# Mamba block with ternary FFN: low parts of the decay matrices shared with GpSimd, one FFN product moved, and zero-state work left out of the first and last block

**Profiler page.** One profiled execution on the slowest core, in us unless ns is written; L12 is line 12 of the kernel. 1 busy time (PEld: TensorE's weight loads), 2 busy tenths in 40 slices (PEclk: granted clock), 3 DMA queues, 4 the chain that ended last, 5 costly groups with the idle time before them and its releaser, 6 DMA issues.

```text
span 1639.8 us, 25533 instructions
## 1 busy us (share of the span) xinstructions
PE 1574.9 (96%) x9206; PEld 757.0 (46%) x9206; DVE 1201.3 (73%) x1868; ACT 890.4 (54%) x1848; POOL 531.8 (32%) x502
## 2 busy tenths in 40 slices
PE   6788899999999999999999999999999999999999
PEld 3334444544444444444445444444444444444444
DVE  7877876698566985689746996569955698567972
ACT  6686526565356644466355663646535564456641
POOL 4246673243033421234121431314403243133320
PEclk9899899999999999999999999999999999999999
DMA  7154430142102330133201332023310233002420
GB/s 262 63 175 138 148 108 14 60 106 72 35 27 68 99 93 1 40 84 91 72 7 47 88 86 59 8 59 91 83 46 27 62 94 94 10 27 73 103 58 26
DMA packets 175613, 119.08 MB, mean 73 GB/s; under 512 B 125280, under 2 KB 127072, under 8 KB 175488
## 3 DMA queue, kind: packets, MB, share of 16 engines
q1 hardware_dynamic: 175488, 117.46, 25.3%
HBM read 94.09 MB, written 23.33 MB: 72 GB/s over the span
## 4 chain that ended last, share of the span: by engine, by line
PE 86%; issue 3%; DVE 2%; POOL 2%; ACT 2%; DMA 1%; DVEq 0%; POOLq 0%; SPq 0%; ACTq 0%
PE bank L564 18%; PE bank L674 17%; PE bank L692 9%; PE bank L474 9%; PE bank L647 9%; PE bank L458 9%; PE bank L484 4%; PE bank L596 3%; PE bank L608 2%; PE bank L581 2%; POOL less L1615 1%; PE bank L441 1%; ACT edc L923 1%; PE bank L631 1%; PE bank L496 0%
## 5 line engine op out<-in xcount | busy, mean ns | idle before, releaser
L564 PE MATMUL bank<-wx_hi,arena 128*128 128x512 f16 x1024 | 320.0, 383 | 0.0
L674 PE MATMUL bank<-xt_hi,q 128*128 128x512 f16 x704 | 267.8, 380 | 0.1
L674 PE MATMUL bank<-xt_lo,q 128*128 128x512 f16 x704 | 267.7, 380 | 0.0
L1583 POOL TENSOR_TENSOR xst<-xdt,dst 128x512 f32<-128x512 f32 x64 | 66.8, 1043 | 487.2 <-DVE xdt L1241 487.2
L564 PE MATMUL bank<-wx_lo,arena 128*128 128x512 f16 x512 | 196.1, 383 | 0.0
L692 PE MATMUL bank<-q,arena 128*128 128x512 fp8e4 x704 | 163.7, 381 | 0.0
L923 ACT ACTIVATE edc<-csl,csv 128x128 f32<-128x128 f32 x512 | 155.6, 387 | 0.8 <-DMA csl<-sums 0.8
L564 PEld LDWEIGHTS bank<-wx_hi,arena 128*128 128x128 f16 x1024 | 101.1, 99 | 115.1 <-issue 4.3
L1287 DVE TENSOR_TENSOR edc<-edc,gt 128x512 f32<-128x512 f32 x128 | 129.1, 1048 | 31.4 <-ACT edc L928 31.3
L1604 POOL TENSOR_TENSOR yac<-yac,xs 128x512 f32<-128x512 f32 x64 | 95.4, 1491 | 152.4 <-DVE yac L1308 152.4
L962 ACT CAST arena<-full 128x512 f16<-128x512 f32 x88 | 54.5, 619 | 148.0 <-DVE full L1354 148.0
(11 more groups left out here) (219 smaller groups left out, 3539.5 us busy)
## 6 DMA issues: line engine op xcount, KB each, us to landing
csl<-sums SPq DMA_DIRECT2D x128, 256.0 KB, 3.7
y_squares<-xs SPq DMA_DIRECT2D x56, 256.0 KB, 2.0
yac<-y_squares SPq DMA_DIRECT2D x168, 64.0 KB, 2.5
res<-x SPq DMA_DIRECT2D x32, 256.0 KB, 3.0
out<-res SPq DMA_DIRECT2D x32, 256.0 KB, 2.0
raw<-w_ffn SPq DMA_DIRECT2D x25, 256.0 KB, 2.9
full<-w_ffn SPq DMA_DIRECT2D x17, 256.0 KB, 4.2
yac<-x SPq DMA_DIRECT2D x16, 256.0 KB, 3.7
```

The lines of the kernel that those rows point to most:

```text
L564: i = pe.matmul(banks[0][:], act[:, k, c * P:(c + 1) * P], wt[:, k, hf * half:(hf + 1) * half], start=(n == 1), stop=(n == 3 * ki))
L674: i = pe.matmul(up_bank(m, j)[:], q12[:, j, m, k, :], part[:, k, :], start=(n == 1), stop=(n == 2 * kd))
L1583: pool.tensor_tensor(by_head(xst[:], hd), by_head(xdt[:], hd), heads_over(sml["dst"][:, c, :], hf * hph, hph, hd), ALU.mult).then_inc(S["x ...
```

**Timings so far.**

| what | value |
|---|---|
| median of three runs | 1642.5 us |
| the profiled execution, its own time | 1641.94 us |
| its span in the trace | 1639.8 us |
| TensorE busy | 1574.9 us, 96% |
| VectorE, ScalarE, GpSimd busy | 73%, 54%, 32% |
| granted TensorE clock, mean | 0.99 |
| TensorE busy in 455 to 655 us (one steady block) | 197.75 of 200 us |
| TensorE busy in 0 to 250 us | about 205 of 250 us |

**Task.**

```python
xn = layernorm(x)                                   # x: (2, 2048, 512)
# mamba branch: 16 heads of 64, state 128
x_branch, z = split(xn @ in_proj_w.T)               # 1024 columns each
x_branch = silu(causal_conv4(x_branch) + conv_b)
proj = x_branch @ x_proj_w.T                        # X, dt, B, C
dt = softplus(dt @ dt_proj_w.T + dt_proj_b);  A = -exp(A_log)
Y = ssd(X * dt, A * dt, B, C)                       # Y_diag (within a chunk) + Y_off (from the state)
Y = (Y + X * D) * silu(z)
attn = Y @ out_proj_w.T
# FFN: 512 -> 1408 -> 512, weights quantised to -1, 0, 1 by their mean magnitude
q(w) = clip(round(w / mean|w|), -1, 1)
ffn = (sigmoid(xn @ q(w1).T) * (xn @ q(w2).T)) @ q(w3).T
out = x + attn + ffn
```

**Change tried.** Six things. (1) From block 1 on, GpSimd makes the low part of the second group of decay matrices of each unit, and VectorE only that of the first; the scale is moved into the gram product so that GpSimd's operation is a plain subtraction. (2) From block 1 on, the first FFN up product is issued in unit 1 and no longer in unit 6. (3) In the first block the units 0 to 3, whose state is zero, have no product with the state, no eviction of it, and no decay of the state; their update is written over the state, and the clears of the state are gone. (4) In the last block the units 4 to 7 do not update the state. (5) In the last block the FFN down products of chunks 2 and 3 are made one after the other and no longer together. (6) In the first block the order of the preparation pieces is another, and the last of them comes after the low parts of the normalised rows of the next block.

```diff
@@ names and order
+FEWER = {"off_mm": 4, "yoff": 4, "sd": 4, "y_skip": 4}
+BESIDE_FFN = [2, 2, 2, 2, 2, 2, 2, 1, 3]
-    prep = list(kinds("O M O M O M O M  O M O M O M O M  M M M S M M M B  T M T M T M M M  T M T M T M T S "
-                      "M T M B T M M T  M T M T M M M M  M T S T B T " + "T T " * beside_ffn))
+    prep = list(kinds("O M O M O M O M  O M O M O M O M  M M M S M M M M  M B M T M T M T  M T M T M T S M "
+                      "M T M T B M T M  T M T M T M M M  S T T T T B " + "T " * sum(BESIDE_FFN)))
+        def has_state(b, u):
+            return b > 0 or u >= FEWER["off_mm"]
+        def goes_on(b, u):
+            return b < nb - 1 or u < 4
@@ tensor_program
-            pe.wait_ge(S["cleared"], 9)
+            pe.wait_ge(S["cleared"], 3)
...
-                    before_chunk(b, u)
+                    if has_state(b, u):
+                        before_chunk(b, u)
...
-                    update(b, u)
+                    if goes_on(b, u):
+                        update(b, u)
...
+                    if b and u == 1:
+                        ffn_up(b, 0)
                     if u + 2 < len(units):
                         project_z(b, u + 2)
-                    elif b and u == 6:
-                        ffn_up(b, 0)
...
-                for together in ((0,), (1,), (2, 3)):
+                for together in ((0,), (1,), (2, 3)) if b < nb - 1 else ((0,), (1,), (2,), (3,)):
                     ffn_down(b, together, between)
@@ scalar_program
-                    act.mul(mdc[2 * (u % 2) + g][:, 0, :], edc[g][:], M_SCALE / B_SCALE ** 2).then_inc(S["m_hi"], 1)
+                    act.copy(mdc[2 * (u % 2) + g][:, 0, :], edc[g][:]).then_inc(S["m_hi"], 1)
@@ vector_program
+                if not has_state(b, u):
+                    dve.tensor_scalar(st, banks[6][:], 1.0 / (B_SCALE * XE_SCALE), None,
+                                      ALU.mult).then_inc(S["state"], 1)
+                    return
...
-                for g in range(2):
+                for g in range(2 if b == 0 else 1):
                     md = mdc[2 * (u % 2) + g]
                     dve.wait_ge(S["m_hi"], at(b, "m_hi", 2 * u + g))
-                    dve.scalar_tensor_tensor(out=md[:, 1, :], in0=edc[g][:], scalar=M_SCALE / B_SCALE ** 2,
-                                             in1=md[:, 0, :], op0=ALU.mult,
-                                             op1=ALU.subtract).then_inc(S["m_lo"], 1)
+                    dve.scalar_tensor_tensor(out=md[:, 1, :], in0=edc[g][:], scalar=1.0, in1=md[:, 0, :],
+                                             op0=ALU.mult, op1=ALU.subtract).then_inc(S[f"m_lo{g}"], 1)
...
-                dve.tensor_tensor(gt[:], by_head(banks[3][:], P),
-                                  upp[:].unsqueeze(1).to_broadcast([P, chunks, P]),
-                                  ALU.mult).then_inc(S["gt"], 1)
+                dve.scalar_tensor_tensor(out=gt[:], in0=by_head(banks[3][:], P), scalar=M_SCALE / B_SCALE ** 2,
+                                         in1=upp[:].unsqueeze(1).to_broadcast([P, chunks, P]),
+                                         op0=ALU.mult, op1=ALU.mult).then_inc(S["gt"], 1)
...
+                if b < nb - 1:
+                    turned(b + 1)
+                hid_lo(b, kf - 1)
                 if b == 0:
                     for kind, n in last:
                         prep_second(kind, n)
-                if b < nb - 1:
-                    turned(b + 1)
-                hid_lo(b, kf - 1)
@@ gpsimd_program
+            def decay(b, u):
+                md = mdc[2 * (u % 2) + 1]
+                pool.wait_ge(S["m_hi"], at(b, "m_hi", 2 * u + 1))
+                pool.tensor_tensor(md[:, 1, :], edc[1][:], md[:, 0, :],
+                                   ALU.subtract).then_inc(S["m_lo1"], 1)
...
-            for b in range(batches):
-                pool.memset(state[b][:], 0.0).then_inc(S["cleared"], 1)
-                for part in state_parts[b]:
-                    pool.memset(part[:], 0.0).then_inc(S["cleared"], 1)
...
                     if u + 1 < len(units):
+                        if b:
+                            decay(b, u + 1)
                         project_x(b, u + 1)
```

More of the change, by code:

```diff
@@ L42 @@
               "silu": 8, "s_lo": 8, "gate": 8, "dt_step": 19, "cs_rest": 2, "bt_lo": 1, "ct_lo": 1, "xst_lo": 8, "st_lo": 8, "gt": 1,
-              "xdt": 8, "xdt_lo": 8, "m_mult": 16, "m_lo": 16, "yoff": 8, "y_added": 8, "state": 8,
+              "xdt": 8, "xdt_lo": 8, "m_mult": 16, "m_lo0": 8, "yoff": 8, "y_added": 8, "state": 8,
               "y_gated": 8, "y_blocks": 8, "yt_lo": 8, "attn": 4, "hid_f": 11, "hid_lo": 11, "out_ready": 4}
 POOL_EVENTS = {"rstd_pow": 1, "halo_in": 8, "halo_out": 8, "convadd": 8, "skip": 8, "xe": 8,
-               "sd": 8, "y_skip": 8}
+               "sd": 8, "y_skip": 8, "m_lo1": 8}
 ONCE = ("y_turned", "first_out", "cleared", "win_hi", "win_lo", "z_hi", "z_lo", "bc_hi", "bc_lo", "wx_hi", "wx_lo",
@@ L51 @@
 PER = {**PE_EVENTS, **ACT_EVENTS, **DVE_EVENTS, **POOL_EVENTS}
+FEWER = {"off_mm": 4, "yoff": 4, "sd": 4, "y_skip": 4}
 BESIDE_UNIT = [[2, 2, 2, 2]] * 7 + [[2, 1, 1, 2]]
+BESIDE_FFN = [2, 2, 2, 2, 2, 2, 2, 1, 3]
 FOLLOWING = {(0, 5): 0, (0, 7): 1, (0, 9): 2, (1, 0): 3, (1, 2): 4, (1, 4): 5, (1, 6): 6, (1, 8): 7}
 def at(block, name, n):
-    return block * PER[name] + n + 1
+    return block * PER[name] + n + 1 - FEWER.get(name, 0)
 def mamba_ffn_block(nc, x, w_in, conv_w, conv_b, w_x, w_xdt, w_dt, dt_bias, a_log, d_skip, w_out,
@@ L91, in mamba_ffn_block @@
     n_ff = 3 * pieces_per
-    beside_ffn = kf - 2
+    beside_ffn = len(BESIDE_FFN)
     units = [(c, hf) for c in (0, 2, 1, 3) for hf in range(halves)]
@@ L103, in kinds @@
             count[kind] += 1
-    prep = list(kinds("O M O M O M O M  O M O M O M O M  M M M S M M M B  T M T M T M M M  T M T M T M T S "
-                      "M T M B T M M T  M T M T M M M M  M T S T B T " + "T T " * beside_ffn))
+    prep = list(kinds("O M O M O M O M  O M O M O M O M  M M M S M M M M  M B M T M T M T  M T M T M T S M "
+                      "M T M T B M T M  M T M T M M M M  S T T T T B " + "T " * sum(BESIDE_FFN)))
     assert Counter(kind for kind, _ in prep) == {"mag": n_ff, "wout": ki, "sums": 3, "scales": 3, "tern": n_ff}
     in_units = sum(map(sum, BESIDE_UNIT))
-    assert in_units + 2 * beside_ffn == len(prep)
+    assert in_units + sum(BESIDE_FFN) == len(prep)
     loaded = [p for p in prep[:in_units] if p[0] in ("mag", "wout", "tern")]
@@ L251, in up_bank @@
             return banks[2 * ((m + 1) % 2) + j]
+        def has_state(b, u):
+            return b > 0 or u >= FEWER["off_mm"]
+        def goes_on(b, u):
+            return b < nb - 1 or u < 4
         def prep_cuts():
             left = list(prep)
-            for n in (*(n for unit in BESIDE_UNIT for n in unit), *[2] * beside_ffn):
+            for n in (*(n for unit in BESIDE_UNIT for n in unit), *BESIDE_FFN):
                 yield [left.pop(0) for _ in range(n)]
@@ L295, in load_prep @@
                     elif use >= 2:
-                        sp.wait_ge(S["m_lo"], at(0, "m_lo", 12 + use))
+                        sp.wait_ge(S[f"m_lo{use - 2}"], at(0, f"m_lo{use - 2}", 7))
                     else:
@@ L571, in before_chunk @@
                 bi = c // (chunks // batches)
-                if u:
+                if u and has_state(b, u - 1):
                     pe.wait_ge(S["yoff"], at(b, "yoff", u - 1))
@@ L590, in scan @@
                 for g in range(2):
-                    pe.wait_ge(S["m_lo"], at(b, "m_lo", 2 * u + g))
+                    pe.wait_ge(S[f"m_lo{g}"], at(b, f"m_lo{g}", u))
                     md = mdc[2 * (u % 2) + g]
@@ L811, in x_branch @@
                     if m < 2:
-                        act.wait_ge(S["m_lo"], at(b - 1, "m_lo", 14 + m))
+                        act.wait_ge(S[f"m_lo{m}"], at(b - 1, f"m_lo{m}", 7))
                     elif m < 4:
@@ L883, in project_x @@
                     act.wait_ge(D[f"y_out{u % 2}"], rounds(b, u) * DMA)
+                elif u >= 2 and not has_state(b, u - 2):
+                    act.wait_ge(S["y_added"], at(b, "y_added", u - 2))
                 elif u >= 2:
@@ L907, in split_state @@
                 act.wait_ge(S["state"], at(b, "state", u))
-                act.wait_ge(S["off_mm"], at(b, "off_mm", u))
+                if has_state(b, u):
+                    act.wait_ge(S["off_mm"], at(b, "off_mm", u))
                 act.mul(state_parts[bi][0][:, cols], state[bi][:, cols], ST_SCALE).then_inc(S["st_hi"], 1)
@@ L917, in decay @@
                     if u:
-                        act.wait_ge(S["m_lo"], at(b, "m_lo", 2 * (u - 1) + g))
+                        act.wait_ge(S[f"m_lo{g}"], at(b, f"m_lo{g}", u - 1))
                     elif g:
@@ L960, in hid_hi @@
                 if m == 8:
-                    act.wait_ge(S["st_mm"], at(b, "st_mm", 7))
+                    act.wait_ge(S["st_mm"], at(b, "st_mm", 7 if goes_on(b, 7) else 3))
```

(61 more changed lines are left out.)

**Predicted.** TensorE, busy 96% of the span, was taken as the bound; 13 (move) + 2.6 (last block) + 3.5 (first block) + 0.6 (end) = 19.7 us saved, predicting 1622.5 us, 1616 to 1633 in 8 of 10 cases.

**Outcome.** The kernel now needs 0.93% less time.

The changed kernel takes 1627.09 us (median of four runs, 1625.81 to 1629.31) beside 1642.83 us before; the ratio is 0.9907, with a 95% interval of 0.9891 to 0.9923. That is 15.7 us less. The profiled execution took 1626.92 us, its span is 1624.8 us.

A forecast was written before the change was run, and what follows sets the result against it.

The forecast's parts named there:

- The move: Blocks 1 to 7, FFN up product ahead of unit 2's scan: 1.85 of 2.04 us waits gained per block, 13 us.
- The split: Low parts: takes 0.65 us a unit from VectorE, but GpSimd's subtraction delays VectorE by nearly that; counted zero.
- The first block: First block: four state products (2.6 us), their evictions and GpSimd's additions go; 2.6 to 5 us, say 3.5.
- The last block and the end: Last block loses four state updates, 12 matmuls, 2.6 us; at the end two evictions become one, 0.6 us.
- The clears: The removed clears end before the statistics do, so their removal was counted as zero.
- The way to the other side: Units 2 to 7: GpSimd's subtraction holds VectorE's round up 0.6 us in 42 units, 25 us back, about 1648; slower 0.04.

**Why the prediction was right, and where its sum was off.**

The forecast was 1622.5 us, 20 us less than before; measured were 1627.09 us, 15.7 us less. The direction and the range held, but the sum came as near as it did partly by luck, as its misses went opposite ways. By the traces, in which the gain is 15.0 us beside a sum of 19.7, the move and the split gave 7.2 us where 13 were forecast, the first block 5.0 us where 3.5 were, the last block and the end 2.8 us where 3.2 were.

**The main cause.** The measured gain has three parts of like size, by the span: 5.0 us in the first block, 5.5 us in six steady blocks (blocks 1 to 6, each from its running sums, a product made once a block ahead of the units, to those of the next), 4.5 us from there to the end. Its largest cause is the move of the first FFN up product into unit 1 together with the split of the low parts: 7.2 us, 5.5 in the steady blocks and 1.7 in the last. The moved product covers the 1.81 us for which TensorE stood ahead of unit 2's scan, waiting for VectorE. With the product put back alone the kernel took 1633.91 us and the wait was there again, at 1.54 us. The move alone made a steady block 0.32 us shorter, the split alone made it no shorter (195.94 beside 195.88 us), and both together made it 0.90 us shorter.

**The move, forecast at 13 us: the step that failed.** It took 1.85 of the 2.04 us that TensorE waited in a block as gained, since 3.5 us of matmuls are more than the wait. The cover worked as said: TensorE came 1.66 us sooner to the third out projection, at 104.27 instead of 105.93 us after the block's running sums. But a filled wait only brings TensorE sooner to the next points where it meets VectorE, and there are two at the end of the units. These are their rows in block 2, first before, then in the changed kernel: VectorE's eviction of the third out projection, TensorE's out projection behind it, which has to wait for that eviction, and VectorE's statistics of the next block's first rows, which wait for the load of these rows.

```profile
602.97 0.68 DVE L1343 SCALAR_TENSOR_TENSOR res<-bank,res 128x512 f32<-128x512 f32 x1
604.83 0.38 PE L647 MATMUL bank<-wo_hi,yt_hi 128*128 128x512 f16 x1
...
609.86 0.70 DVE L1101 BATCH_NORM_STATS2 stats<-yac 128x6 f32<-128x512 f32 x1 [5.01 <-DMA yac<-x]
```

```profile
596.93 0.68 DVE L1380 SCALAR_TENSOR_TENSOR res<-bank,res 128x512 f32<-128x512 f32 x1
597.67 0.39 PE L660 MATMUL bank<-wo_hi,yt_hi 128*128 128x512 f16 x1
...
603.91 0.69 DVE L1122 BATCH_NORM_STATS2 stats<-yac 128x6 f32<-128x512 f32 x1 [5.11 <-DMA yac<-x]
```

At the first point TensorE stood 1.2 us behind the end of the eviction before (111.97 us after the running sums beside 110.79). Now it would have come at 110.32 us, while the eviction ended at 110.55, only 0.24 us sooner than before. That cost TensorE 0.24 us in the mean of the six steady blocks (0 to 0.55). At the second point VectorE makes the statistics ahead of its next FFN operations, for one of which (`full`, read from a bank) TensorE waits. TensorE's stretch from this out projection to the next takes 16.40 us in all blocks of the kernel before, where the statistics start at most 5.03 us after it. In the changed kernel they start 5.92 to 6.50 us after it, and the stretch grows by just what they are later than 5.62 us: 0.30 us at 5.92, 0.88 us at 6.50, and 0.51 us in the mean of six. So 1.66 us less 0.24 and 0.51 leave 0.91 us, and 0.92 us a block were measured.

With the low parts all on VectorE the two points cost 1.17 and 0.46 us, and the block was only 0.32 us shorter than without the move. With VectorE's work cut (the state's low part for 64 of 512 columns in units 2 to 7) they cost 0.02 us together, and a block took 194.27 us, 1.61 us less than with neither move nor split.

**The split, counted as zero: right for the split alone, wrong beside the move.** With the first and last block's changes in both, the split alone changed a steady block from 195.88 to 195.94 us, since unit 2's scan, for which TensorE waits, did not come sooner (38.53 beside 38.46 us after the running sums). With the move it was worth 0.58 us a block (1630.02 us without it, 2.9 us more than the changed kernel). The prediction's argument, that GpSimd delays VectorE by nearly what it relieves, held for half: 35.1 us of low parts left VectorE, 17.7 us came back in `yac` by `gate` and `xdt`, and the `edc` products (`edc` by `gt`) took 14.8 us less, which it had not reckoned with and whose cause was not tried (sums from 300 to 1600 us). And it priced the split only where it was to help: in unit 0, where VectorE has nothing to do between the low part and `xdt`, the collision stands on the chain. The changed kernel there, on VectorE, GpSimd and ScalarE:

```profile
304.07 1.22 ACT L954 CAST mdc<-edc 128x512 f16<-128x512 f32 x2 [0.24 <-DVE edc L1314]
304.72 0.69 DVE L1321 SCALAR_TENSOR_TENSOR mdc<-edc,mdc 128x512 f16<-128x512 f32 x1
305.20 0.59 ACT L906 ACTIVATE xs<-bank 128x512 f32<-128x512 f32 x1
305.37 1.15 POOL L1635 TENSOR_TENSOR mdc<-edc,mdc 128x512 f16<-128x512 f32 x1 [30.36 <-ACT mdc L954]
305.82 1.25 DVE L1264 TENSOR_TENSOR xdt<-xs,dt 128x512 f32<-128x512 f32 x1 [0.41 <-ACT xs L906]
```

`xdt` takes 1.25 us beside the subtraction. With unit 0's part back on VectorE it takes 0.69 us, here in block 2:

```profile
497.23 1.29 DVE L1321 SCALAR_TENSOR_TENSOR mdc<-edc,mdc 128x512 f16<-128x512 f32 x2
497.71 0.59 ACT L906 ACTIVATE xs<-bank 128x512 f32<-128x512 f32 x1
498.45 0.69 DVE L1264 TENSOR_TENSOR xdt<-xs,dt 128x512 f32<-128x512 f32 x1
```

This new wait of 0.49 us in seven blocks, 3.4 us, is shown to be the subtraction's: with it taken out of unit 0 alone, the wait is gone and the kernel takes 1620.96 us, 6.1 us less. A steady block is 0.87 us shorter there: TensorE and VectorE both come 0.45 us sooner to the end of the units, and TensorE loses 0.32 us there instead of 0.75.

**The first block, forecast at 3.5 us: 5.0, and for another reason.** It was put down to four state products left out (2.6 us of matmuls) and their company; the order of the preparation pieces was not reckoned with. With the old order put back alone the block had 3.9 of the 5.0 us again and the kernel took 1631.91 us, 4.8 us more (waits for VectorE's sums were 5.2 us before, 4.8 us with the old order and 1.0 us in the changed kernel). That leaves about 1.1 us for the work left out, less than its 2.6 us of matmuls, as other waits grew by 1.3 us. In the kernels that share this first block its end is spread over 4 us, so these sizes are loose, and as the products were not put back alone, theirs can't be told from zero.

**The last block and the end, forecast at 2.6 and 0.6 us: right as a sum.** With the move and the split both undone, the stretch from block 7's running sums to the end took 164.61 us beside 167.44 before, 2.8 us less where 3.2 were forecast. The two were not tried apart. The remaining 1.7 us of 4.5 are the move and the split in that block: with the product put back alone the stretch took 164.60 us. There the 1.7 us are gained in full, and no wait shows at the end of the units; that this is because VectorE has no state to update in units 4 to 7 was not tried.

**The clears, counted as zero,** were not tried alone.

**The way to the other side** (GpSimd's subtraction holds up VectorE by 0.6 us a unit, 1648 us) did not come: `yac` by `gate` was held up by 0.33 us in units 1 to 6 against 0.6 us that the low part had cost, and no scan from unit 2 on waited.

**What to carry to other kernels.**

A wait filled on the busiest engine is worth no more than the slack at the next points where it meets another chain. Before counting it, compare the arrivals there: here TensorE came 1.66 us sooner, where it had 1.2 us of slack to VectorE's eviction and 0.6 us to the statistics of the next rows (block 2 before). Two changes that each move a different chain belong together in the sum: alone they gave 0.32 us and nothing a block, together 0.90. An operation handed to another engine is priced per place, since the same subtraction set off no wait of TensorE in the units where the chain had room, and one of 0.49 us in the one unit where the next operation on the chain ran beside it.

**What the runs showed of the hardware.**

What GpSimd's subtraction holds up goes here by where VectorE's operands lie. In unit 6 of block 1 in the changed kernel, the operation that reads a bank beside SBUF runs at its usual 0.69 us, and the next, with both inputs in SBUF, takes 1.02 us:

```profile
387.86 0.69 DVE L1354 SCALAR_TENSOR_TENSOR yac<-bank,yac 128x512 f32<-128x512 f32 x1
387.90 1.16 POOL L1635 TENSOR_TENSOR mdc<-edc,mdc 128x512 f16<-128x512 f32 x1 [1.88 <-ACT mdc L954]
388.58 1.02 DVE L1357 TENSOR_TENSOR yac<-yac,gate 128x512 f32<-128x512 f32 x1
```

Without the subtraction the second took 0.69 us, and its end here, 389.60, is 0.54 us behind GpSimd's at 389.06. The Trainium skill, page "SBUF — State Buffer", section "Who interferes with whom", says: "A DVE instruction with two SBUF inputs contends with a GpSimd instruction that reads SBUF", and that one with at most one SBUF input, outside the modes that take both port pairs, does not. Both rows agree. By that rule an operation moved to GpSimd is best put beside evictions.

The same load into the same place is not equally quick each time. From its issue to the first statistics on its rows it took 3.30 to 3.80 us in the six steady blocks of the changed kernel, 3.04 to 3.26 us with unit 0's subtraction back on VectorE, and 3.02 to 4.07 us with VectorE's work cut. As VectorE makes these statistics ahead of its FFN operations, a late load reached TensorE in the changed kernel: in each of the six blocks the stretch from the out projection on was longer, to 0.01 us, by what the statistics started later than 5.62 us after it.
